# Row gathers lent to SyncE and ScalarE: byte offsets listed on one partition, eight lent gathers in place of three

### Which function is being tuned?

```python
emb = tables[jnp.arange(N_FEAT)[None, :], inputs]
flat = emb.reshape(B, N_FEAT * EMBED)
lz = flat @ lin_w + lin_b
delta = jnp.einsum('bfe,of->boe', emb, inner_w)
lp = jnp.sqrt(jnp.sum(delta * delta, axis=-1))
prod_out = jnp.concatenate([lz, lp], axis=1)
h = jax.nn.relu(prod_out @ w1 + b1)
return jax.nn.sigmoid(h @ w2 + b2)
```

### Which lines change?

The row numbers of the lent gathers and the short chunks are multiplied by the row size (256 bytes) on VectorE, and twelve small DMAs lay them out as lists on one partition. One load then fills 16 or 20 registers, and each row DMA takes its byte offset straight from its register. SyncE now fetches the lent gather of eight tiles (2, 4, 6, 8, 10, 12, 13, 14). The 256 rows of the short chunks go to ScalarE, 20 in each of tiles 1 to 12 and the last 16 in tile 13, between its copies of blocks 0 and 2.

```diff
--- before.py
+++ after.py
@@ -27,9 +27,11 @@
     fp32 = mybir.dt.float32
     i32 = mybir.dt.int32
     u32 = mybir.dt.uint32
+    u8 = mybir.dt.uint8
     ALU = mybir.AluOpType
     ACT = mybir.ActivationFunctionType
 
@@ -61,9 +63,12 @@
     FULL = TILES - 1
     FINAL = FULL + 1
     FIRST_STEP = [u * STEPS for u in range(FULL + 1)] + [FULL * STEPS + SB // STEP_B, (FULL + 1) * STEPS]
-    LENT = (4, 7, 10)
+    LENT = (2, 4, 6, 8, 10, 12, 13, 14)
+    PART = range(1, FULL - 1)
+    PART_ROWS = 20
     LENT_C, LENT_H = FH - 1, 1
-    AHEAD = 8
+    AHEAD = 16
+    ROW = E * 4
 
     def is_small(u):
         return u >= FULL
@@ -83,6 +88,7 @@
                    for v in range(u % BUF, u + 1, BUF))
 
     table_rows = tables.rearrange("f v e -> (f v) e")
+    table_bytes = tables.rearrange("f v e -> (f v e)").bitcast(u8)
     small_dram = r_inputs.rearrange("(g b t) f -> b t g f", b=SB, t=TILES)
     idx_dram = r_inputs.rearrange("(h b t) f -> b t h f", h=2, t=TILES)
     out_dram = out.rearrange("(p t) o -> p (t o)", p=P)
@@ -109,6 +115,10 @@
         small_feat = sb("small_feat", [P, 4, SHORT_C + 1])
         small_row = sb("small_row", [P, 4, SHORT_C + 1], u32)
         small_no = sb("small_no", [P, 4, SHORT_C + 1], i32)
+        lent_off = sb("lent_off", [P, len(LENT)], u32)
+        short_off = sb("short_off", [SHORT_P, 4], u32)
+        lent_list = sb("lent_list", [1, P * len(LENT)], u32)
+        short_list = sb("short_list", [1, SHORT_P * 4], u32)
         emb = [sb(f"emb{s}", [P, FH, 2, E]) for s in range(BUF)]
         lent = [sb(f"lent{i}", [P, 2, E]) for i in range(len(LENT))]
         short = [sb(f"short{i}", [SHORT_P, 2, E]) for i in range(2)]
@@ -163,6 +173,8 @@
         bias_done = sem("bias_done")
         bias_ready = sem("bias_ready")
         gathered = [[sem(f"gathered{s}_{k}") for k in range(len(BLOCKS))] for s in range(BUF)]
+        offs_ready = sem("offs_ready")
+        lists_loaded = [sem("lent_list_loaded"), sem("short_list_loaded")]
         lent_loaded = [sem(f"lent_loaded{i}") for i in range(len(LENT))]
         short_loaded = [sem(f"short_loaded{i}") for i in range(2)]
         tile_turned = sem("tile_turned")
@@ -187,6 +199,16 @@
             eng.dma_start(idx_raw[fh * HB:(fh + 1) * HB, tiles, :, :],
                           idx_dram[:, tiles, :, fh * FH:(fh + 1) * FH]).then_inc(loaded, 16)
 
+        def lend(eng, name, offsets, places):
+
+            regs = [eng.alloc_register(f"{name}_{i}") for i in range(len(places))]
+            eng.load(regs, offsets)
+            for reg, (dst, loaded) in zip(regs, places):
+                row = table_bytes[bass.ds(eng.snap(reg, donate=True), ROW)]
+                eng.dma_start(dst.bitcast(u8), row).then_inc(loaded, 16)
+            for reg in regs:
+                eng.free_register(reg)
+
         @block.sync
         def _(sp):
             load_indices(sp, 0, slice(0, 1), idx_loaded[0])
@@ -201,20 +223,19 @@
                 sp.dma_start(small_raw[fq * SB:(fq + 1) * SB, :, 0:F],
                              small_dram[:, FULL, :, :]).then_inc(small_idx_loaded, 16)
 
-            def lend(places, loaded):
-                for first in range(0, len(places), AHEAD):
-                    group = places[first:first + AHEAD]
-                    rows = [sp.value_load(row) for row, _ in group]
-                    for row, (_, dst) in zip(rows, group):
-                        sp.dma_start(dst, table_rows[bass.ds(row, 1), :]).then_inc(loaded, 16)
-
-            sp.wait_ge(rows_ready, 3)
-            for i, t in enumerate(LENT):
-                lend([(idx_row[p:p + 1, t, LENT_H, LENT_C:LENT_C + 1], lent[i][p:p + 1, LENT_H, :])
-                      for p in range(P)], lent_loaded[i])
-            for i in range(2):
-                lend([(small_row[p:p + 1, 2 * i + h, SHORT_C:SHORT_C + 1], short[i][p:p + 1, h, :])
-                      for h in range(2) for p in range(SHORT_P)], short_loaded[i])
+            sp.wait_ge(offs_ready, 1)
+            for i in range(len(LENT)):
+                sp.dma_start(lent_list[0:1, i * P:(i + 1) * P],
+                             lent_off[:, i:i + 1]).then_inc(lists_loaded[0], 16)
+            sp.wait_ge(offs_ready, 2)
+            for i in range(4):
+                sp.dma_start(short_list[0:1, i * SHORT_P:(i + 1) * SHORT_P],
+                             short_off[:, i:i + 1]).then_inc(lists_loaded[1], 16)
+            sp.wait_ge(lists_loaded[0], len(LENT) * 16)
+            for i in range(len(LENT)):
+                for p0 in range(0, P, AHEAD):
+                    lend(sp, f"lent{i}_{p0}", lent_list[0:1, i * P + p0:i * P + p0 + AHEAD],
+                         [(lent[i][p:p + 1, LENT_H, :], lent_loaded[i]) for p in range(p0, p0 + AHEAD)])
             sp.wait_ge(sig_ready, 1)
             sp.dma_start(out_dram, y_sig[:, :]).then_inc(out_stored, 16)
             sp.wait_ge(out_stored, 16)
@@ -444,8 +465,16 @@
                 act.wait_ge(tile_turned, u * NB + k + 1)
                 keep_turned(nc.scalar.copy, u, k).then_inc(xt_kept[0], 1)
 
+            short_places = [(short[i][p:p + 1, h, :], short_loaded[i])
+                            for i in range(2) for h in range(2) for p in range(SHORT_P)]
             for u in range(FINAL + 1):
                 turned_block(u, 0)
+                if u in PART:
+                    if u == PART[0]:
+                        act.wait_ge(lists_loaded[1], 4 * 16)
+                    first = (u - PART[0]) * PART_ROWS
+                    places = short_places[first:first + PART_ROWS]
+                    lend(act, f"short{u}", short_list[0:1, first:first + len(places)], places)
                 turned_block(u, 2)
                 if BUF <= u < FINAL:
                     act.wait_ge(square_done, u - BUF + 1)
@@ -504,6 +533,11 @@
             last.then_inc(inner_spread, 1)
             dve.wait_ge(idx_loaded[1], 4 * 16)
             full_rows(1, FULL, 1)
+            dve.wait_ge(rows_ready, 2)
+            for i, t in enumerate(LENT):
+                last = nc.vector.tensor_scalar(lent_off[:, i:i + 1], idx_row[:, t, LENT_H, LENT_C:LENT_C + 1],
+                                               float(ROW), None, ALU.mult)
+            last.then_inc(offs_ready, 1)
             dve.wait_ge(feat_ready, 6)
             dve.wait_ge(small_idx_loaded, 4 * 16)
             for fq in range(4):
@@ -512,6 +546,9 @@
                                  small_feat[part, :, :])
             last.then_inc(idx_split, 1)
             rows_of(small_feat[:, :, :], small_lim[:, :, :], small_row[:, :, :], 2)
+            dve.wait_ge(rows_ready, 3)
+            nc.vector.tensor_scalar(short_off[:, :], small_row[0:SHORT_P, :, SHORT_C], float(ROW), None,
+                                    ALU.mult).then_inc(offs_ready, 1)
             dve.wait_ge(outer_kept, 1)
             for q in range(Q):
                 dve.wait_ge(column_turned, q + 1)
```

### Where does the old version spend its time?

The page is one execution under the profiler, slowest core; times in us unless marked ns, Lnnn a source line. Parts: engine busy times, 40 slices in busy tenths (PEclk is TensorE's granted clock), DMA queues, the critical chain, the costliest instruction groups (busy, mean ns, idle before and its releaser), DMA issues.

```text
span 536.6 us, 12002 instructions
## 1 busy us (share of the span) xinstructions
PE 359.4 (67%) x3759; PEld 311.9 (58%) x3759; DVE 180.5 (34%) x642; ACT 171.3 (32%) x584; POOL 389.9 (73%) x423
## 2 busy tenths in 40 slices
PE   1698777774964749477484955749487473954886
PEld 0498666673854638366383854638376362844675
DVE  4610436161512415143061613315152140613333
ACT  1211436151613405142051613305152240614334
POOL 6777777777777777777777777777777777777740
PEclk9999977786577855867567587855857685577758
DMA  9221222222121222222122222221212122221100
GB/s 166 28 29 26 30 29 28 27 28 29 28 27 29 29 28 27 29 28 29 27 30 27 28 28 28 29 28 28 29 28 28 27 29 27 29 28 28 28 20 2
DMA packets 21617, 16.48 MB, mean 31 GB/s; under 512 B 13314, under 2 KB 14978, under 8 KB 21554
## 3 DMA queue, kind: packets, MB, share of 16 engines
q0 software_dynamic: 13152, 13.49, 19.0%
q1 hardware_dynamic: 7744, 2.15, 2.2%
q10 hardware_dynamic: 658, 0.07, 0.1%
HBM read 15.68 MB, written 0.01 MB: 29 GB/s over the span
## 4 chain that ended last, share of the span: by engine, by line
POOL 68%; issue 22%; PE 5%; DVE 3%; ACT 1%; DMA 1%; DVEq 0%; ACTq 0%; POOLq 0%
POOL emb L252 67%; DVE pairs L414 2%; PE sums L368 1%; PE head L334 1%; PE gram L354 1%; PE turned L320 1%; ACT pairs L414 1%; POOL lent L252 1%; DMA emb<-in_L_rec_tables_dram,idx_row 1%; DMA idx_raw<-in_r_inputs_dram 0%; PE head L374 0%; DVE square L544 0%; ACT lp L460 0%; PE sums L378 0%; DVE xt L400 0%
## 5 line engine op out<-in xcount | busy, mean ns | idle before, releaser
L252 POOL DMA_INDIRECT emb<-in_L_rec_tables_dram,idx_row x384 | 362.8, 945 | 118.1 <-issue 116.8
L414 ACT COPY pairs<-gram 26x56 f32<-26x56 f32 (+1 forms) x512 | 122.6, 240 | 66.7 <-PE gram L354 59.8
L414 DVE COPY pairs<-gram 26x56 f32<-26x56 f32 (+1 forms) x512 | 127.8, 250 | 39.3 <-PE gram L354 31.1
L354 PE MATMUL gram<-xt 64*128 64x104 f32 x1024 | 102.1, 366 | 31.5 <-DVE pairs L414 23.1
L320 PE MATMUL turned<-ident,emb 128*128 128x128 f32 x204 | 52.7, 390 | 98.7 <-DMA emb<-in_L_rec_tables_dram,idx_row 84.4
L354 PEld LDWEIGHTS gram<-xt 64*128 64x128 f32 x1024 | 92.3, 268 | 41.5 <-ACT pairs L414 29.1
L334 PE MATMUL head<-xt,fold 64*32 64x64 f32 (+1 forms) x1768 | 101.8, 280 | 0.0
L334 PEld LDWEIGHTS head<-xt,fold 64*32 64x32 f32 x1768 | 89.9, 145 | 14.1 <-issue 14.0
L320 PEld LDWEIGHTS turned<-ident,emb 128*128 128x128 f32 x204 | 31.6, 190 | 109.1 <-DMA emb<-in_L_rec_tables_dram,idx_row 94.1
L397 ACT COPY xt<-turned 128x512 f32<-128x512 f32 x30 | 30.6, 1021 | 174.8 <-PE turned L320 174.8
L397 DVE COPY xt<-turned 128x512 f32<-128x512 f32 (+1 forms) x30 | 20.8, 695 | 192.0 <-PE turned L320 192.0
(11 more groups left out here) (51 smaller groups left out, 62.6 us busy)
## 6 DMA issues: line engine op xcount, KB each, us to landing
emb<-in_L_rec_tables_dram,idx_row POOLq DMA_INDIRECT x384
lent<-in_L_rec_tables_dram SPq DMA_DIRECT2D x384, 0.2 KB
short<-in_L_rec_tables_dram SPq DMA_DIRECT2D x256, 0.2 KB
lin_sb<-in_L_rec_lin_w_dram SPq DMA_DIRECT2D x1, 1664.0 KB, 8.6
emb<-in_L_rec_tables_dram,small_row POOLq DMA_INDIRECT x24
idx_raw<-in_r_inputs_dram SPq DMA_DIRECT2D x4, 45.5 KB, 7.3
w_sb<-in_L_rec_w_dram ACTq DMA_DIRECT2D x1, 64.0 KB
small_raw<-in_r_inputs_dram SPq DMA_DIRECT2D x4, 13.0 KB, 2.7
```

The source lines that it names most:

```text
L252: nc.gpsimd.indirect_dma_start(dst[:, h, :], None, table_rows, bass.IndirectOffsetOnAxis(ap=idx, axis=0)).then_inc(gathered[s][k], 16)
L354: last = nc.tensor.matmul(gram[n % GRAMS][:, h, g * K:(g + 1) * K], xt[s][rows, b0:b0 + QUAD, :].rearrange("p b f -> p (b f)"), xt[s][rows ...
L414: last = copy(dst[:, :, first:first + STEP_B - j:QUAD, :], src[j * SLOTS:j * SLOTS + F, :, :, j, l * Q:l * Q + nf])
```

### What were the times without the change?

| quantity | value |
| --- | --- |
| median of 3 runs | 539.34 us (538.39 to 541.3) |
| the profiled execution | 538.48 us, span 536.6 us |
| busy GpSimd (POOL) | 389.9 us, 73% of the span |
| busy TensorE matmul (PE) | 359.4 us, 67% |
| busy VectorE (DVE) / ScalarE (ACT) | 180.5 us, 34% / 171.3 us, 32% |
| TensorE's granted clock, mean | 0.723 |
| SyncE's wait for the final sigmoid | 35.6 us |

### What did the forecast say?

GpSimd's gather issue was taken to bound the kernel until tile 14's block 2, at 484 us. Four gathers fewer ahead of it, 4 x 1.24 us = 5.0 us, gave 534.3 us, range 531.5 to 538.5 us.

### Faster or slower?

The edit saved 1.0% of the run time.

The changed kernel took 534.42 us (median of 4 runs, 533.94 to 536.42) against 539.33 us before (4 runs, 538.39 to 541.3): a ratio of 0.990, 95% interval 0.9877 to 0.9924, or 4.9 us less.

A forecast was written before the change was run, and what follows sets the result against it.

The forecast's parts named there:

- tile 14's own lent gather: Tile 14's gather on GpSimd: it lies in block 3, behind block 2, so lending it is off the path.
- The four gathers: GpSimd ahead of tile 14's block 2: seven lent gathers in place of three, 4 x 1.24 us = 5.0 us less.
- SyncE keeps up: SyncE's 1024 lent rows: about 0.44 us each, ending near 475 us, with tile 14 needing its last at about 484 us.
- The load shared by a group: SyncE's register load for several rows at once: 0.03 us a row.
- The spacing of the row DMAs: SyncE's DMAs within a group: 0.415 us apart as before; dropping the address arithmetic should shorten it, by no stated amount.
- ScalarE's rows are free: ScalarE between its copies of blocks 0 and 2: 20 rows cost about 8.7 us and fit the 9.6 us gap.
- The way to a slower kernel: ScalarE rows at 0.6 us: 12 us outlast the gap, 13 tiles some 2 us later, about 553 us; slower: chance 0.15.

### Why was the prediction right, and where a term was off?

**The main cause.** The kernel is 4.9 us faster because GpSimd issues four gathers fewer before the last one that the end depends on, the last gather of block 2 (of four blocks) in tile 14. GpSimd's gathers follow one another every 1.25 us from 4 us to 484 us without a wait for any other engine. A gather is "lent" when SyncE fetches its 128 rows by plain DMAs in GpSimd's place; the change lends five more, four of them ahead of that point. In the changed kernel the last gather of tile 14's block 2 ended at 479.29 us instead of 484.05 us, and the way from there to the end kept its length (52.7 against 52.6 us). With the list of lent gathers set back to three tiles, and the lists, the shared loads and ScalarE's part kept, the gather ended at 484.00 us and the kernel took 539.6 us: the gain was gone, to within 1.8 us (ratio to the kernel before 0.9984, interval 0.9966 to 1.0002).

**That tile 14's own lent gather counts for nothing.** The prediction counted four gathers and not five, since tile 14's is issued behind block 2. The traces bear it out: without that gather lent, block 2 ended at 479.17 us, with it at 479.29 us; with tile 11's lent in its place, at 477.64 us. The times can't show it: the three kernels took 535.28, 534.42 and 535.11 us, each with a spread of over 2 us, and as ratios to the kernel before, run beside each, 0.9908, 0.990 and 0.9902. The 1.25 us expected of tile 11's gather didn't show in the median. The four gathers at 1.24 us make 5.0 us; the traces have 4.76 us and the times 4.9 us. That the median came within 0.1 us of the 534.3 us forecast is closer than its spread of 2.5 us lets anyone aim, and so in part luck.

**SyncE keeps up.** Predicted were 0.44 us a row and an end of its rows near 475 us, just ahead of the need at 484 us. It took 0.406 us a row and was done at 440.5 us. Two terms were mis-sized, in opposite directions. The load shared by a group was put at 0.03 us a row, with no row of the trace before behind it, and took 0.077 us (1.23 us for 16 registers). The spacing of the row DMAs was carried over as 0.415 us, and fell to 0.32 us with the byte offset straight from the register (seven DMAs of SyncE in 2.12 us, each 0.22 us long). The prediction expected it to shrink, but put no number on it. That the shared load is what makes room was shown with single loads: 0.64 us a row instead of 0.41 us, and 737.5 us for the kernel.

The Trainium skill, "DMA: Bandwidth & Descriptors", section "Latency and other measured facts", gives a floor of about 600 ns for a `tensor_load` and says that the compiler unrolls it fourfold to amortize it. A single load of a register from SBUF took 0.27 us here (median of 1024), less than that floor, and the measurement decides. That the cost of a load can be spread agrees with these runs, at 0.077 us a register in a load of 16.

**ScalarE's rows are free.** Predicted were 8.7 us for 20 rows in a gap of 9.6 to 10.9 us between its copies of blocks 0 and 2. The load took 1.43 us and the DMAs 6.6 to 6.9 us, but most of the load ran while the engine still copied block 0, so that only 7.2 us lay in the gap. The gap was at times narrower than predicted, 8.4 us in tile 5 and 8.9 us in tile 11; at 8.7 us the rows would not have fitted in tile 5. They were out 1.2 us ahead of block 2's copy there, and 5.0 and 2.4 us ahead in tiles 8 and 9. In tiles 1 to 4, where TensorE was behind from the setup, the rows did hold the copy up, in tile 2 by 3.2 us, but those tiles still ran faster than GpSimd (27.9 us, from 105.56 to 133.42 us, against 25 x 1.25 = 31 us or more), and with two buffers GpSimd never waited. The way to a slower kernel that the prediction named, rows that outlast the gap, is real: with 40 rows at a time in six tiles the copies waited 16 us, a tile took 36.8 us, the last two tiles gave back 11.7 us, and the kernel took 550.8 us.

No run has the short rows on SyncE together with eight lent gathers. By an estimate from these numbers they would have come too late: 440.5 us + 256 x 0.406 us = 544 us, while TensorE turned the first of them at 501.5 us.

The same page of the Trainium skill, section "SWDGE vs HWDGE vs iDMA", assigns anything irregular to GpSimd and plain DMAs to the other two engines. This trace shows both sides: a gather of 128 rows costs GpSimd 1.25 us, and SyncE 128 x 0.406 = 52 us in plain DMAs. It pays here, where GpSimd was the limit and SyncE had the time.

### What carries over to other kernels?

When one engine paces the kernel by issuing, count the pieces of its work that stand ahead of the last one that the end waits for; only those are worth taking off, at their spacing (busy and issue together) and not at their busy time. An engine with time to spare can take them at forty times the cost, provided each piece is done before it is needed; so divide the time to each deadline by the cost of a row. On an engine that also works on the path, it isn't the busy share that decides but the length of the gap in which the extra work is put.

### What did the runs show of the hardware?

- A load of many registers from SBUF is far cheaper than as many single loads: 0.27 us for one, 1.23 us for 16 on SyncE, 1.43 us for 20 on ScalarE, that is 0.07 to 0.08 us a register when they are shared.
- A row DMA with a register offset occupied the queue for 0.22 us on SyncE and 0.24 us on ScalarE. Two in a row stood 0.32 us apart on SyncE and 0.34 us on ScalarE ((6.64 - 0.24) / 19), and 0.415 us on SyncE in the kernel before, where one more register operation a row (0.04 us) turned the row number into an offset.
- A register load on ScalarE ran beside the engine's own copy: 20 registers took 1.43 us, and the first DMA that used them began 0.5 us after the copy's end.
- The last 50 us differed by 4 us between profiled executions: 52.6 us at a mean granted clock of TensorE of 0.73 and 56.7 us at 0.59. The same 28 matmuls took 3.36 us at a granted clock of 1.00 and 6.21 us at 0.51. These are the upper and the lower of the clock's two levels, 2.4 and 1.2 GHz, which the Trainium skill, "TensorE: Matmul & The Clock Gate", section "What's actually happening", gives as well; the ratio of 1.85 between the two durations fits that. Beside such differences six runs a kernel didn't resolve a gain of 1.25 us.
